# Eight-core state-space and ternary-FFN layer: the first layernorm's rows transposed by the DMA crossbar, with a new placing of the attention steps

### Which function is being tuned?

```python
n = layernorm(x)
delta = sigmoid(n @ W_t.T + b_t) * 0.99 + 0.01
a, bu = exp(A * delta), n @ W_b.T + b_b
h = scan(h[t] = a[t] * h[t-1] + bu[t])            # along the sequence, 16 states
x = x + ((h @ W_c.T + b_c) + n * D) @ W_o.T + b_o
n = layernorm(x)
scale(w) = max(mean(abs(w), axis=1), 1e-5)
tern(w)  = clip(round(w / scale(w)), -1, 1) * scale(w)
r = relu(n @ tern(w_fc).T + gate * (n @ v.T @ fast_b.T @ u.T))
y = x + (r * r) @ tern(w_proj).T
```

### Which lines change?

The rows `xn` are stored by GpSimd to a DRAM buffer `xn_d`, and SyncE loads them back with a transposing DMA, one load for a group of 256 rows; the transposes on TensorE and the copies on ScalarE are gone. The sigmoid, an addition and a reciprocal on VectorE, becomes a logarithm and an exponential on ScalarE. The diagonal `dg` of a weight scale is made by GpSimd and not by VectorE. The places of the attention are renumbered on all engines; in the opening and in tile 0 three places go to two steps, and the FFN of tile 0 begins one step sooner (`LAG`). The `woT` load is cut into eight, between the weight loads, and all four first subtiles of `x` are loaded first. ScalarE's places, which move in the same way, are left out of this diff.

```diff
-LAG = 7
-LEAD0 = 22
+LAG = 6
+LEAD0 = 23
...
+    xn_d = dram("xn_d", [NSUB, P, D], BF16, "Internal")
...
-    xnT = at(184320, "xnT", [P, 4, DCH, P], BF16)
+    xnT = at(184320, "xnT", [P, 2, DCH, 256], BF16)
...
-    def first_pos(u):
-        return u + 4 if u < 12 else u - 1 if u >= 17 else -1
-    def place(i, unit_no):
-        return unit_no - LEAD0 if i == 0 else unit_no
+    def three_in_two(k):
+        return range(max(3 * k // 2, 0), max(3 * (k + 1) // 2, 0))
+    def at_step(u):
+        if u < 9:
+            return three_in_two(u + 4)
+        return three_in_two(u - 3) if u >= 16 else range(0)
+    def at_chunk(i, unit_no):
+        return three_in_two(unit_no - LEAD0) if i == 0 else range(unit_no, unit_no + 1)
...
+        def load_xnT(g):
+            if g >= 2:
+
+                sy.wait_ge(p_y, 4 * (g - 1))
+            if g == 2:
+
+                sy.wait_ge(p_wt, NPJ + 2 * NFC)
+            for k in range(2):
+                sy.wait_ge(d_xns[k], 16 * (g + 1))
+            sy.dma_start_transpose(out=xnT[:, g % 2],
+                                   in_=xn_d[2 * g:2 * g + 2].rearrange("s p d -> (s p) d")
+                                   ).then_inc(d_xt[g % 2], 16)
...
-        for s in range(2):
+        for s in range(4):
             sy.dma_start(out=xa[:, s], in_=x_in[s]).then_inc(d_x0[s], 16)
...
-        sy.dma_start(out=wo_s[:], in_=woT.rearrange("(c p) m -> p c m", p=P)).then_inc(d_wo, 16)
...
         for u in range(11, NU):
             load_unit(u)
+            if u < 11 + DCH:
+                sy.dma_start(out=wo_s[:, u - 11], in_=woT[P * (u - 11):P * (u - 11) + P, :]
+                             ).then_inc(d_wo, 16)
+            if u == 12 or u == 14:
+                load_xnT((u - 12) // 2)
...
         for i in range(NT):
-            for s in range(4 * i, 4 * i + 4):
+            for s in range(4 * i, 4 * i + 3):
                 load_x1(s)
             if i + 1 < NT:
+                load_xnT(2 * i + 2)
+                load_xnT(2 * i + 3)
+            load_x1(4 * i + 3)
+            if i + 1 < NT:
                 load_xn2T(i + 1)
...
+        def store_xn(grp):
+            for s in (2 * grp, 2 * grp + 1):
+                g.wait_ge(v_n1, s + 1)
+                g.dma_start(out=xn_d[s], in_=xn[:, s % 2]).then_inc(d_xns[s % 2], 16)
...
-        load_x(1)
+        for c in range(NFC):
+            g.wait_ge(v_sc, DCH + c + 1)
+            if c >= 2:
+                g.wait_ge(p_wt, NPJ + 2 * (c - 1))
+            g.tensor_scalar(out=dg[:, c % 2], in0=ident[:], scalar1=sfc[:, c % 2:c % 2 + 1],
+                            scalar2=None, op0=ALU.mult).then_inc(g_dg, 1)
+            if c == 12 or c == 14:
+                load_x(c // 2 - 2)
+        load_x(6)
+        load_x(7)
         for i in range(NT):
+            if i + 1 < NT:
+                store_xn(2 * i + 2)
+                store_xn(2 * i + 3)
             if i == 0:
...
-        def evict1(s):
-            sc.wait_ge(p_t1, s + 1)
-            if s >= 4:
-                sc.wait_ge(p_y, 2 * (s - 4) + 2)
-            sc.activation(out=xnT[:, s % 4], in_=b16(pT), func=AF.Copy).then_inc(a_e1, 1)
...
             sc.activation(out=e1[:], in_=pT[32:32 + NS, 0:256], func=AF.Exp, scale=-1.0,
-                          bias=nbt[:, 0:1])
+                          bias=nbt[:, 0:1]).then_inc(a_q, 1)
             sc.activation(out=bu[:], in_=pT[0:NS, 0:256], func=AF.Identity,
                           bias=bb_s[:, 0:1]).then_inc(a_z, 1)
+            sc.wait_ge(a_q, 3 * g + 1)
+            sc.activation(out=e1[:], in_=e1[:], func=AF.Ln, bias=1.0).then_inc(a_q, 1)
         def decay(g):
-            sc.wait_ge(v_q, g + 1)
+            sc.wait_ge(a_q, 3 * g + 2)
+            sc.activation(out=e1[:], in_=e1[:], func=AF.Exp, scale=-1.0).then_inc(a_q, 1)
+            sc.wait_ge(a_q, 3 * g + 3)
             sc.activation(out=e1[:], in_=e1[:], func=AF.Exp, scale=A99[:, 0:1],
                           bias=A01[:, 0:1]).then_inc(a_xp, 1)
...
-        def sigmoid(g):
-            ve.wait_ge(a_z, g + 1)
-            ve.tensor_scalar(out=e1[:], in0=e1[:], scalar1=1.0, scalar2=None,
-                             op0=ALU.add).then_inc(v_q1, 1)
-            ve.wait_ge(v_q1, g + 1)
-            ve.reciprocal(out=e1[:], in_=e1[:]).then_inc(v_q, 1)
...
-            if u >= NPJ:
-                ve.tensor_scalar(out=dg[:, c % 2], in0=ident[:],
-                                 scalar1=sfc[:, c % 2:c % 2 + 1], scalar2=None, op0=ALU.mult)
...
+        def attention(places, t):
             a, b = 2 * t, 2 * t + 1
-            if pos == 0:
-                stats1(a)
-            if pos == 3:
-                norm1(a)
-            if pos == 5:
-                stats1(b)
-            if pos == 8:
-                norm1(b)
-            if pos == 11:
-                sigmoid(a)
-            if pos == 14:
-                scan(a)
-            if pos == 17:
-                sigmoid(b)
-            if 18 <= pos < 22:
-                residual(4 * a + pos - 18)
-            if pos == 20:
-                scan(b)
-            if pos == 22:
-                stats2(a)
-            if pos == 25:
-                shift2(a)
-            if 24 <= pos < 28:
-                residual(4 * b + pos - 24)
-            if pos == 28:
-                stats2(b)
-            if pos == 31:
-                shift2(b)
+            for pos in places:
+                if pos == 0:
+                    stats1(a)
+                if pos == 4:
+                    norm1(a)
+                if pos == 6:
+                    stats1(b)
+                if pos == 10:
+                    norm1(b)
+                if pos == 17:
+                    scan(a)
+                if pos == 21 or pos == 22:
+                    residual(4 * a + pos - 21)
+                if pos == 24 or pos == 25:
+                    residual(4 * a + pos - 22)
+                if pos == 26:
+                    stats2(a)
+                if pos == 27:
+                    scan(b)
+                if pos == 30:
+                    shift2(a)
+                if pos == 31 or pos == 32:
+                    residual(4 * b + pos - 31)
+                if pos == 34 or pos == 35:
+                    residual(4 * b + pos - 32)
+                if pos == 36:
+                    stats2(b)
+                if pos == 40:
+                    shift2(b)
...
-        def transpose1(s):
-            te.wait_ge(v_n1, s + 1)
-            if s % 2:
-                te.wait_ge(a_e1, s)
-            elif s:
-                te.wait_ge(a_z, s // 2)
-            for dc in range(DCH):
-                last = te.transpose(b16(pT)[:, dc], xn[:, s % 2, dc * P:dc * P + P], ident[:])
-            last.then_inc(p_t1, 1)
-
         def scan_in(g):
-            te.wait_ge(a_e1, 2 * g + 2)
+            te.wait_ge(d_xt[g % 2], 16 * (g // 2 + 1))
             if g == 0:
                 te.wait_ge(d_wbt, 16)
-            k = 2 * (g % 2)
+            else:
+                te.wait_ge(a_z, g)
             for dc in range(DCH):
-                last = te.matmul(pT[:, 0:256], wbt_b[:, dc], xnT[:, k:k + 2, dc],
+                last = te.matmul(pT[:, 0:256], wbt_b[:, dc], xnT[:, g % 2, dc],
...
+        def attention(places, t):
             a, b = 2 * t, 2 * t + 1
-            if pos == 4:
-                transpose1(2 * a)
-            if pos == 6:
-                transpose1(2 * a + 1)
-            if pos == 9:
-                scan_in(a)
-            if pos == 11:
-                transpose1(2 * b)
-            if pos == 13:
-                transpose1(2 * b + 1)
-            if pos == 15:
-                scan_in(b)
-            if 16 <= pos < 20:
-                attention_out(4 * a + pos - 16)
-            if 22 <= pos < 26:
-                attention_out(4 * b + pos - 22)
+            for pos in places:
+                if pos == 11:
+                    scan_in(a)
+                if pos == 19 or pos == 20:
+                    attention_out(4 * a + pos - 19)
+                if pos == 21:
+                    scan_in(b)
+                if pos == 22 or pos == 23:
+                    attention_out(4 * a + pos - 20)
+                if pos == 29 or pos == 30:
+                    attention_out(4 * b + pos - 29)
+                if pos == 32 or pos == 33:
+                    attention_out(4 * b + pos - 30)
```

More of the change, by code:

```diff
@@ L191, in build_nc @@
     d_x1s = [sem(f"d_x1s{i}") for i in range(NXA)]
+    d_xns = [sem(f"d_xns{i}") for i in range(2)]
+    d_xt = [sem(f"d_xt{i}") for i in range(2)]
     d_x2s = [sem(f"d_x2s{i}") for i in range(2)]
@@ L196, in build_nc @@
     d_y = [sem(f"d_y{i}") for i in range(NXF)]
-    g_ms, g_id, g_v, g_gt = sem("g_ms"), sem("g_id"), sem("g_v"), sem("g_gt")
-    p_gt, p_woc, p_t1, p_b, p_y, p_wt = (sem("p_gt"), sem("p_woc"), sem("p_t1"),
-                                         sem("p_b"), sem("p_y"), sem("p_wt"))
+    g_ms, g_id, g_v, g_gt, g_dg = (sem("g_ms"), sem("g_id"), sem("g_v"), sem("g_gt"),
```

(105 more changed lines are left out.)

10 lines of the change are left out of this document (3 added, 7 removed).

### What does the profiler show before the change?

How to read it: one execution, slowest core, us unless ns; L and a number is a source line. 1 busy time by engine, 2 the same in 40 slices (tenths; PEclk the granted TensorE clock), 3 DMA queues, 4 the chain that set the end, 5 groups by cost and what they waited for, 6 DMA issues and landing times.

```text
span 1297.0 us, 16474 instructions; the slowest of 8 cores (1284.8 to 1297.0 us)
## 1 busy us (share of the span) xinstructions
PE 1142.4 (88%) x5868; PEld 546.4 (42%) x5868; DVE 529.3 (41%) x926; ACT 383.6 (30%) x657; POOL 76.0 (6%) x138
## 2 busy tenths in 40 slices
PE   1286569899998999999989998999989999999997
PEld 1143346544443444344434444444434444444443
DVE  4499869744333224331433233322442243321211
ACT  3467668621132104120323013210412042302300
POOL 1000200001100100010001000010001000100000
PEclk9788579999999999999999999999999999999999
DMA  9856474402600520034102510152004400131001
GB/s 264 261 155 187 155 207 139 142 33 99 195 1 33 195 78 20 33 130 126 37 17 84 161 65 1 49 180 87 12 33 147 114 33 33 65 98 65 1 33 49
DMA packets 66801, 123.66 MB, mean 95 GB/s; under 512 B 38017, under 2 KB 39041, under 8 KB 66706
## 3 DMA queue, kind: packets, MB, share of 16 engines
q1 hardware_dynamic: 49778, 65.55, 18.1%
q0 software_dynamic: 16944, 57.06, 11.9%
HBM read 72.69 MB, written 41.94 MB: 88 GB/s over the span
## 4 chain that ended last, share of the span: by engine, by line
PE 75%; DVE 7%; issue 6%; DMA 4%; SPq 3%; ACT 3%; POOL 0%; DVEq 0%; ACTq 0%; POOLq 0%
PE bank L879 32%; PE bank L863 30%; PE bank L805 7%; DMA xn2T<-xn_d 2%; ACT r L477 2%; SPq L283 1%; DVE tern L655 1%; DVE xa L569 1%; DVE tern L661 1%; DMA xf<-wproj 1%; PE bank L788 1%; PE bank L779 1%; PE bank L807 1%; DVE e L550 1%; SPq L284 1%
## 5 line engine op out<-in xcount | busy, mean ns | idle before, releaser
L863 PE MATMUL bank<-xn2T,w 128*128 128x512 bf16 x2048 | 468.2, 383 | 11.7 <-DMA xn2T<-xn_d 11.7
L879 PE MATMUL bank<-w,r 128*128 128x512 fp8e4 x2048 | 445.1, 379 | 2.1 <-DVE srow L753 2.1
L477 ACT ACTIVATE r<-bank 128x512 bf16<-128x512 f32 x256 | 152.8, 597 | 694.1 <-PE bank L863 693.8
L863 PEld LDWEIGHTS bank<-xn2T,w 128*128 128x128 bf16 x2048 | 200.2, 99 | 245.5 <-issue 23.5
L879 PEld LDWEIGHTS bank<-w,r 128*128 128x128 bf16 x2048 | 200.2, 98 | 243.0 <-issue 2.3
L667 DVE TENSOR_TENSOR r<-r 128x1024 bf16<-128x1024 bf16 x128 | 88.2, 689 | 328.4 <-ACT r L477 328.4
L673 DVE TENSOR_TENSOR bank<-bank,srow 128x512 f32<-128x512 f32 x64 | 44.8, 699 | 334.1 <-PE bank L879 334.1
L805 PE MATMUL bank<-wod,xnT 128*128 128x512 bf16 x512 | 126.1, 391 | 32.5 <-DVE xa L569 30.5
L805 PEld LDWEIGHTS bank<-wod,xnT 128*128 128x128 bf16 x512 | 49.2, 99 | 98.0 <-issue 45.0
L836 PE MATMUL bank<-ident,tern 128*128 128x128 bf16 x256 | 26.5, 266 | 68.2 <-DVE tern L661 60.6
L836 PEld LDWEIGHTS bank<-ident,tern 128*128 128x128 bf16 x256 | 20.7, 120 | 80.6 <-issue 80.3
(11 more groups left out here) (87 smaller groups left out, 653.1 us busy)
## 6 DMA issues: line engine op xcount, KB each, us to landing
x_d<-xa POOLq DMA_DIRECT2D x32, 512.0 KB, 3.9
xf<-x_d SPq DMA_DIRECT2D x32, 512.0 KB, 3.2
y_out<-xf POOLq DMA_DIRECT2D x32, 512.0 KB, 2.9
xa<-x_in POOLq DMA_DIRECT2D x28, 512.0 KB, 6.5
xf<-wfc SPq DMA_DIRECT2D x18, 512.0 KB, 3.9
xn_d<-xn POOLq DMA_DIRECT2D x32, 256.0 KB, 2.3
wu_w<-wproj SPq DMA_DIRECT2D x12, 512.0 KB, 14.5
wu_w<-wfc SPq DMA_DIRECT2D x12, 512.0 KB, 4.3
```

What stands on the lines that cost most here:

```text
L477: sc.activation(out=r2[:, hc], in_=pF[(HCH * i + hc) % 3][:], func=AF.Relu).then_inc(a_relu, 1)
L863: last = te.matmul(pF[n % 3][:], w1[:, hc, dc], xn2T[:, dc], start=(dc == 0), stop=(dc == DCH - 1))
L879: last = te.matmul(pO[n % 2][:], r2[:, hc, P * (s % 4):P * (s % 4) + P], w2[:, 4 * half:4 * half + 4, hc], start=(hc == 0), stop=(hc == HC ...
```

### What were the times without the change?

| what | value |
|---|---|
| median of 3 runs | 1298.87 us (1295.82 to 1299.48) |
| profiled execution, its own time | 1298.54 us |
| its span on the slowest core | 1297.0 us (cores: 1284.8 to 1297.0) |
| TensorE matmul busy | 1142.4 us, 88% of the span |
| VectorE / ScalarE / GpSimd busy | 529.3 / 383.6 / 76.0 us |
| TensorE busy in 0-100, 100-200, 200-300 us | 39.94, 63.77, 94.11 us |
| TensorE busy in 400-530, 530-660, 660-790 us | 124.60, 123.86, 123.25 us |
| DMA share in 0-100, 100-200, 400-530 us | 0.78, 0.63, 0.23 |
| store of a subtile's `xn2`, median to landing | 2.3 us |
| chain that ended last | PE 75%, DVE 7%, issue 6%, DMA 4% |

### Did it help?

New time over old: 0.971, so faster.

The changed kernel took 1263.18 us (median), the kernel before 1299.17 us beside it; the ratio is 0.971 with a 95% interval of 0.966 to 0.976. One of the four runs of the changed kernel took 1350.57 us, with the cores of one die at a lower granted clock (0.89 to 0.90), and is left out of the ratio. The profiled execution took 1264.22 us, its span is 1262.7 us on the slowest core, and the cores lie between 1244.6 and 1262.7 us (before: 1284.8 to 1297.0).

What follows compares the result with a forecast made beforehand. From about 260 us on TensorE was taken as the bound. Steady stretch 12.1 + 10.2 + 27.7 = 50.0 us, less 5 for misses, opening zero: 1299 - 45 = 1254 us, range 1236 to 1282 us.

Steps and rivals of the forecast that it cites:

- the term for the tiles: Steady stretch, 400 to 1180 us: up to 50.0 us of TensorE time leaves, 5 us allowed for misses, about 45 us saved.
- the term for the opening: Start of the kernel: gains and losses from the changed loads and places counted as zero in sum.
- the cause of the largest wait: Ahead of the output projection: 27.7 us of TensorE waits put down to a 1741 ns reciprocal on VectorE.
- Up to 50 us leave the steady stretch, 45 net: TensorE, 400 to 1180 us: 12.1 us transposes, 10.2 us waiting before them, 27.7 us output projection waits; 5 us off for misses.
- the 5 us allowed for misses: Six tiles of the steady stretch: 5 us taken off the saving for transposed rows that come too late.
- The additions are late because of the reciprocal of 1741 ns: Before the output projection: residual additions stand on VectorE behind the reciprocal; moving it to ScalarE and earlier additions remove 27.7 us.
- Transposed rows arrive in time in the tiles: Tiles: loads land after 5 to 8 us, first rows 18 to 21 us after tile start, needed after 21.9 us.
- The opening: zero for the sum: Opening: cutting the 4 MB load helps, a late transposing load before the first scan matmul hurts; zero net, called less sure.
- the hazard: Opening: first scan matmul at step 3 stands behind a transposing load issued late in a crowded queue; no separate size.
- The way to a slower kernel, late loads everywhere: Twelve late transposing loads in the steady stretch cost 8.3 us each, 100 against 50 saved, about 1349 us; slower 0.07.

### Why was the prediction right in sum and wrong in its parts?

It said 1254 us in a range of 1236 to 1282, and 1263 us was measured. That the sum came so near is in part luck: the term for the tiles was some 22 us too small, the term for the opening some 28 us too good, and the cause of the largest wait was misread.

The main cause of the measured gain is that VectorE's residual additions no longer come late. In the kernel before, an addition stood in VectorE's stream behind the square of the newest FFN chunk, and that square waits for ScalarE's relu. The change puts the attention's work ahead of the square in tiles 1 to 7, and at its new places the additions also stand further ahead of the matmuls that need them; TensorE's waits for them between 400 and 1180 us fell from 27.7 to 0.0 us. Exchanging the two statements in the kernel before, with nothing else changed, took it from 1296.18 to 1245.42 us: more than the whole change won.

- *Up to 50 us leave the steady stretch, 45 net.* Direction and mechanism (TensorE's waits there) were right, the size too small: from tile 1's first matmul to the last matmul of the first FFN product the median core needs 67.1 us less (889.5 to 822.4). The exchange alone gives 49.4 of them in the kernel before; the whole change without the exchange gives 63.5 (826.0 us), so the two overlap, and beyond the exchange the rest of the change, the transposes taken off TensorE among it, adds 17.7. The term was mis-sized in two ways. It was read from 780 us of the 890: over all of them the waits are 43.8 us and not 37.9 (slowest core), and the transposes by estimate 12.1 x 24/20 = 14.5 us, since 24 subtiles pass and not 20. And of the waits it counted the idle time only: the exchange took 40.4 us of waiting out of this stretch (43.8 to 3.4) and saved 49.4. Most of the other 9 us is the clock: after one wait of 2.24 us the granted clock averaged 0.61 over the next 3.2 us, and eight matmuls took 2.98 us and not 1.89; five of twelve such waits were followed by a lower clock. Between 400 and 1180 us it rose from 0.99 to 1.00, by estimate 0.01 x 780 = 8 us. Of the 5 us allowed for misses the median core needed under 1.
- *The additions are late because of the reciprocal of 1741 ns.* This step failed. With the reciprocal kept on VectorE at 1741 ns and the attention's work, the reciprocal in it, put ahead of the square, the wait is 0.0 us between 400 and 1180 us. In the kernel before each tile had three such waits: one of 0.55 us behind the reciprocal, and two of 2.2 and 2.3 us behind a square. That the additions stand earlier at the new places was right in direction; with the old order of the statements put back in the changed kernel 3.1 us of waiting were left and the tile stretch was 826.0 us. The prediction has them two or three places ahead of the matmuls that need their bank; the code has most of them one place ahead.
- *Transposed rows arrive in time in the tiles.* Right: landing took 4.5 us, estimated 5 to 8, and behind 400 us TensorE never waited for them on the slowest core.
- *The opening: zero for the sum.* This step failed, by 27.9 us up to tile 1's first matmul (by 22.7 in a second execution of the same opening). The prediction named the hazard, a transposing load issued late in a crowded queue and a scan matmul at step 3, and set it against the cut-up `woT` load; that cut won nothing that can be told (with the load whole the product of `woT` started at 82.5 us, with the pieces at 81.6 and 78.8 in two executions). This product started at 70.3 us before. A part of that first loss of 8.5 to 11.3 us, 4.6 to 7.4, is the transposing itself: with plain loads of the same bytes the product starts at 74.2 us. It is not that the transposed rows come later than plain ones, for the plain loads land no sooner: the transposing load held SyncE's queue for 14.4 us, the plain one for 0.53, and the loads of `woT` stand behind it. Nor is it TensorE's stall at the scan matmul, 20.9 us long as it is: moved six steps later, the stall went over to `woT` (9.4 to 19.4 us) and the time stayed at a ratio of 0.971. The Trainium skill, "Advanced Engine Details and Errata", section "X-Bar Transpose (TRN2)", says that transposing DMAs are as fast as regular ones. In the time to landing this opening agrees (13 to 17 us after the issue over the cores, 14 to 18 for the plain load); in what the DMA engines moved meanwhile it does not (160 to 240 GB/s with the engines full, beside 252 to 308).
- *Between the woT product and tile 1* another 16 us were lost. The trace names the waits, 39.5 us on TensorE between 160 and 400 us against 24.0: 5.4 us for tile 1's first transposed rows, 2.4 us more for `xn2T`, the rest in the main at the weights' steps. The granted clock there is a little lower, too: 0.88 to 0.90 over the cores before, 0.86 to 0.88 after. Whether GpSimd's `dg`, the earlier start of the FFN or the places set these was not tried and stays open.
- *The way to a slower kernel, late loads everywhere,* came true in the opening only.

So about 67 us won in the tiles, 28 lost before them and 2.5 at the tail (65.8 us from the last such matmul to the end, 63.3 before) make the 37 us by which the median core became faster (1290.3 to 1253.1). Nearly three quarters of the gain in the tiles, 49.4 of 67.1 us, can be had without any transposing load.

### What carries over to other kernels?

When an engine waits for a small operation of another, look at what stands ahead of that operation in its own stream, and at what *that* waits for: an instruction which waits for the newest result should stand behind work whose inputs are old. A large change that renumbers places as well should be priced against the renumbering alone; here one exchange of statements beat it. Moving work to an engine that idles on average helps only where it idles: before the change the DMA engines were 0.24 busy in the tiles and 0.78 in the first 100 us, and the transposing loads cost TensorE no wait in the one and brought part of a delay of 8.5 to 11.3 us in the other.

### What did the runs show of the hardware?

A transposing load of 256 rows, 4.5 us to land in the tiles, landed after 16.8 us in the crowded opening and held SyncE's queue for 14.4 us; the two plain loads of the same bytes at the same places landed after 18.2 and 20.3 us and held the queue for 0.53 and 2.40. While the first transposing load was under way the DMA engines were fully busy and moved 160 GB/s, beside 252 with the plain loads. Issued by ScalarE's queue a transposing load landed after 26.3 us and held ScalarE itself for 13.4 us. A TensorE wait of 2.24 us was followed by 3.2 us at a granted clock of 0.61, a mix of the two levels of 1.2 and 2.4 GHz; the engine had worked at 1.00 until then. Four more of the twelve waits of 2.2 to 2.3 us were followed by 0.60 to 0.72, the other seven by 1.00.
